# Two field blocks' exponentials added on VectorE, four groups summed on TensorE, and the first product in parts of 6, 5 and 2

### What does this kernel compute?

```python
def _cin(inputs, params):          # inputs: (512, 40, 32)
    res = inputs
    outs = []
    for wq, wk, wv, cw in params:  # two layers, cw: (1, 40*40, 200), (1, 40*200, 200)
        x0_wk = inputs * wk
        x0_wv = inputs * wv
        xi_wq = res * wq
        phi = jnp.einsum('bfk,bgk->bkfg', x0_wk, xi_wq)
        alpha = jax.nn.softmax(phi, axis=2)          # over the 40 fields f
        x = alpha * jnp.transpose(x0_wv, (0, 2, 1))[:, :, :, None]
        x = x.reshape(Bb, Kk, -1)
        out = jnp.einsum('bkc,cj->bjk', x, cw[0])
        outs.append(out)
        res = out
    return jnp.concatenate(outs, axis=1).sum(axis=-1)
...
h = jnp.concatenate([z, dense_ctx], axis=1)
h = jnp.maximum(h @ W_top1 + b_top1, 0.0)
h = jnp.maximum(h @ W_top2 + b_top2, 0.0)
y = h @ W_top3
```

### What was edited?

VectorE adds the exponentials of field blocks 0 and 1 into a new tile `e1_two`, between the second and the third normalisation. TensorE's `sums` then handles four groups and not five: the added pair, and blocks 2, 3 and 4. The sums start at block 2; the order at a step's end is block 3, the pair, block 4. The first layer's product of 13 matmuls is issued in parts of 6, 5 and 2 instead of 6 and 7, with the last two where the sum of block 0 stood, and ScalarE copies its result (`res`) after the third exponential, not before it. To make room, `best0_neg` lies in the tile `z_acc`, its computation stands one step later, and two waits guard the shared place.

```diff
--- before.py
+++ after.py
@@ -121,7 +121,6 @@
         vt = sb("vt", [P, 2 * NI, P])
         ways = [sb(f"ways{i}", [P, 3, OCT, F]) for i in range(2)]
         best0 = [sb(f"best0_{i}", [P, OCT, F]) for i in range(2)]
-        best0_neg = sb("best0_neg", [P, OCT, F])
         ends = sb("ends", [P, 2, OCT])
         wd = [sb(f"wd{i}", [P, OCT, 2, F]) for i in range(2)]
         top_d = sb("top_d", [P, OCT, 2])
@@ -137,10 +136,12 @@
         e1 = [sb(f"e1_{i}", [P, GROUPS, NI, 2 * G1]) for i in range(2)]
         inv1 = sb("inv1", [P, G1])
         inv_bc = sb("inv_bc", [P, GROUPS, 2 * G1])
+        e1_two = sb("e1_two", [P, GROUPS, 2 * G1])
         vsel = sb("vsel", [P, GROUPS, 2 * NI, K])
         pooled = sb("pooled", [P, 2, G1])
         stage = [sb(f"stage{i}", [HG, 2, F, OCT_ROWS]) for i in range(2)]
         z_acc = sb("z_acc", [P, 2, G1])
+        best0_neg = z_acc[:, :, :].rearrange("p r g -> p (r g)")[:, 0:OCT * F].rearrange("p (t f) -> p t f", f=F)
         zt = sb("zt", [HG + DENSE, 4, B])
         b1 = sb("b1", [P, H1 // P])
         b2 = sb("b2", [P, H2 // P])
@@ -223,6 +224,8 @@
         diag_ready = sem("diag_ready")
         args1_done = sem("args1_done")
         exp1_ready = sem("exp1_ready")
+        two_ready = sem("two_ready")
+        two_summed = sem("two_summed")
         sum1_done = sem("sum1_done")
         inv1_ready = sem("inv1_ready")
         inv_out = sem("inv_out")
@@ -475,9 +478,10 @@
                     dve.scalar_tensor_tensor(out=best0[o % 2][:, :, :], in0=w[:, R, :, :], scalar=0.0,
                                              in1=ends[:, 0, :].unsqueeze(2).to_broadcast([P, OCT, F]),
                                              op0=ALU.is_ge, op1=ALU.mult).then_inc(best_parts, 1)
-                o = octet_at(n, 6)
+                o = octet_at(n, 5)
                 if o is not None:
                     w = ways[o % 2]
+                    need(dve, z_folded, (n - 2) // OCT + 1)
                     dve.scalar_tensor_tensor(out=best0_neg[:, :, :], in0=w[:, R, :, :], scalar=0.0,
                                              in1=ends[:, 1, :].unsqueeze(2).to_broadcast([P, OCT, F]),
                                              op0=ALU.is_lt, op1=ALU.mult).then_inc(best_parts, 1)
@@ -521,8 +525,15 @@
                     for h in range(2):
                         dve.stream_shuffle(r1_dup[:, h, :], r1[:, :], [KH * h + k % KH for k in range(K)]).then_inc(r1_spread, 1)
                 if prev:
-                    for b in range(GROUPS):
-                        normalise(n - 1, b)
+                    normalise(n - 1, 0)
+                    normalise(n - 1, 1)
+                if tile(n):
+                    dve.wait_ge(exp1_ready, NI * n + 2)
+                    need(dve, two_summed, n)
+                    dve.tensor_tensor(e1_two[:, :, :], e1[n % 2][:, :, 0, :], e1[n % 2][:, :, 1, :], ALU.add).then_inc(two_ready, 1)
+                if prev:
+                    normalise(n - 1, 2)
+                    normalise(n - 1, 3)
                 prepare(n)
                 q = n % BLOCK_TILES - EMB_STEP
                 if tile(n) and 0 <= q < EMB_PARTS and n // BLOCK_TILES + 1 < BLOCKS:
@@ -599,11 +610,6 @@
                     exp1(n, 1)
                 if prev:
                     spread(n - 1, 1)
-                if tile(n + 2):
-                    m = n + 2
-                    act.wait_ge(res_done, m + 1)
-                    need(act, z0_done, (m - RING + OCT // 2) // OCT + 1 if m >= RING else 0)
-                    act.copy(res[:, m % RING, :], res_ps).then_inc(res_copied, 1)
                 if done:
                     m = n - 2
                     act.wait_ge(pooled_turned, m + 1)
@@ -619,6 +625,11 @@
                     relu_h1(1, 0, EARLY)
                 if here:
                     exp1(n, 2)
+                if tile(n + 2):
+                    m = n + 2
+                    act.wait_ge(res_done, m + 1)
+                    need(act, z0_done, (m - RING + OCT // 2) // OCT + 1 if m >= RING else 0)
+                    act.copy(res[:, m % RING, :], res_ps).then_inc(res_copied, 1)
                 if prev:
                     spread(n - 1, 2)
                 if n == TILES:
@@ -646,6 +657,7 @@
                     split_rows(n // BLOCK_TILES + 1, n % BLOCK_TILES - SPLIT_STEP)
 
             def copy_z(k):
+                act.wait_ge(best_ready, min(k + 1, OCTS))
                 if z0_tiles(k):
                     act.wait_ge(z0_done, k + 1)
                     act.copy(z_acc[:, 0, :], z_view[:, 0, 0:G1]).then_inc(z_copied, 1)
@@ -725,14 +737,19 @@
                 last.then_inc(args1_done, 1)
 
             def sums(m, i):
-                pe.wait_ge(exp1_ready, NI * m + i + 1)
-                if i == 0:
+                if i == 1:
+                    pe.wait_ge(two_ready, m + 1)
+                else:
+                    pe.wait_ge(exp1_ready, NI * m + i + 1)
+                if i == 2:
                     pe.wait_ge(res_copied, min(m + 3, TILES))
                 for h in range(2):
                     for b in range(GROUPS):
-                        last = pe.matmul(sum_ps[b * K:(b + 1) * K, :], sel_w[:, h, :],
-                                         e1[m % 2][:, b, i, h * G1:(h + 1) * G1],
-                                         start=i == 0 and h == 0, stop=i == NI - 1 and h == 1)
+                        part = e1_two[:, b, :] if i == 1 else e1[m % 2][:, b, i, :]
+                        last = pe.matmul(sum_ps[b * K:(b + 1) * K, :], sel_w[:, h, :], part[:, h * G1:(h + 1) * G1],
+                                         start=i == 2 and h == 0, stop=i == NI - 1 and h == 1)
+                if i == 1:
+                    last.then_inc(two_summed, 1)
                 if i == NI - 1:
                     last.then_inc(sum1_done, 1)
 
@@ -868,16 +885,17 @@
                 if here:
                     args1(n, 0)
                 if tile(n + 2):
-                    res0(n + 2, 0, TCHUNKS // 2)
+                    res0(n + 2, 0, 6)
                 if here:
                     args1(n, 1)
                 if tile(n + 2):
-                    res0(n + 2, TCHUNKS // 2, TCHUNKS)
+                    res0(n + 2, 6, 11)
                 if done:
                     turn_pooled(n - 2)
                 if here:
                     args1(n, 2)
-                    sums(n, 0)
+                if tile(n + 2):
+                    res0(n + 2, 11, TCHUNKS)
                 if k is not None:
                     fold_z(k)
                 if n == TILES:
@@ -893,7 +911,7 @@
                 z1_at(1)
                 if here:
                     args1(n, 3)
-                    sums(n, 1)
+                    sums(n, 2)
                 if prev:
                     pool1(n - 1, 1)
                 z1_at(2)
@@ -904,8 +922,8 @@
                 if prev:
                     pool1(n - 1, 2)
                 if here:
-                    sums(n, 2)
                     sums(n, 3)
+                    sums(n, 1)
                     sums(n, 4)
                 z1_at(3)
```

### What does the profiler show before the change?

The page is one execution under the profiler, slowest core; times in us unless marked ns, Lnnn a source line. Parts: engine busy times, 40 slices in busy tenths (PEclk is TensorE's granted clock), DMA queues, the critical chain, the costliest instruction groups (busy, mean ns, idle before and its releaser), DMA issues.

```text
span 2714.0 us, 87131 instructions
## 1 busy us (share of the span) xinstructions
PE 2575.2 (95%) x39316; PEld 1965.3 (72%) x39316; DVE 2008.2 (74%) x1714; ACT 1831.1 (67%) x2141; POOL 1913.1 (70%) x984
## 2 busy tenths in 40 slices
PE   0699999999999999999999999999999999999988
PEld 0577777777777777777777777777777777777765
DVE  0387887877777787877778777777877777787752
ACT  0377777677767777677777767777776776777652
POOL 7878778676778878766667878776676767767620
PEclk9899999999999999999999999999999999999998
DMA  1011233332333323323323333232322323223242
GB/s 36 21 53 58 64 87 91 91 94 81 90 91 88 96 87 86 97 85 91 89 83 94 88 95 88 84 97 86 93 87 82 93 81 101 87 82 107 86 132 97
DMA packets 136287, 231.77 MB, mean 85 GB/s; under 512 B 16635, under 2 KB 103483, under 8 KB 135916
## 3 DMA queue, kind: packets, MB, share of 16 engines
q1 hardware_dynamic: 130796, 223.56, 27.8%
q0 software_dynamic: 5120, 2.63, 0.7%
HBM read 213.02 MB, written 13.11 MB: 83 GB/s over the span
## 4 chain that ended last, share of the span: by engine, by line
PE 71%; DVE 9%; DMA 8%; ACT 6%; issue 3%; POOL 3%; ACTq 0%; POOLq 0%
PE wide L722 17%; PE bank_r L706 17%; PE bank_r L733 13%; PE bank_q L746 10%; PE wide L697 5%; DVE e L454 5%; DMA inv_bc<-inverse 4%; DMA inverse<-inv 4%; ACT e L558 4%; PE bank_z L783 3%; PE bank_q L754 2%; DVE inv L507 2%; ACT bank_i L565 2%; PE bank_q L763 2%; POOL rows L343 1%
## 5 line engine op out<-in xcount | busy, mean ns | idle before, releaser
L454 DVE TENSOR_TENSOR e<-e,bank_i 128x2000 f32<-128x2000 f32 x512 | 1145.6, 2237 | 496.7 <-ACT bank_i L565 496.1
L558 ACT ACTIVATE e<-wide 128x1600 f32<-128x1600 f32 x640 | 964.6, 1507 | 297.7 <-PE wide L722 294.0
L722 PE MATMUL wide<-xr,diag 32*128 32x200 f32 x10240 | 616.1, 354 | 35.6 <-ACT e L558 17.2
L706 PE MATMUL bank_r<-cw,x0t 128*128 128x200 f32 x3328 | 636.5, 343 | 3.3 <-ACT x0t L584 3.3
L706 PEld LDWEIGHTS bank_r<-cw,x0t 128*128 128x128 f32 x3328 | 558.1, 191 | 64.4 <-issue 60.3
L722 PEld LDWEIGHTS wide<-xr,diag 32*128 32x128 f32 x10240 | 421.3, 184 | 221.6 <-issue 113.4
L733 PE MATMUL bank_r<-e,consts 128*32 128x200 f32 x10240 | 511.3, 336 | 9.4 <-ACT res L606 8.9
L565 ACT COPY bank_i<-inv_bc 128x400 f32<-128x400 f32 x512 | 254.6, 497 | 327.8 <-DMA inv_bc<-inverse 182.2
L357 POOL TENSOR_TENSOR diag<-wd,consts 128x1280 f32<-128x1280 f32 x128 | 307.0, 2398 | 228.2 <-PE wide L722 227.5
L390 POOL TENSOR_TENSOR x_pad<-x_pad,ways 128x1600 f32<-128x1600 f32 x128 | 462.1, 3611 | 1.5 <-DVE x_pad L515 1.5
L746 PE MATMUL bank_q<-e,vsel 128*32 128x200 f32 x8192 | 447.5, 336 | 2.3 <-ACT stage L616 2.3
(11 more groups left out here) (77 smaller groups left out, 1766.5 us busy)
## 6 DMA issues: line engine op xcount, KB each, us to landing
inv_bc<-inverse SPq DMA_DIRECT2D x512, 200.0 KB, 3.2
cw<-in_cw SPq DMA_DIRECT2D x303, 312.5 KB
inverse<-inv SPq DMA_DIRECT2D x128, 100.0 KB
rows<-in_tbl,ids_sb POOLq DMA_INDIRECT x160, 2.6
e<-in_cw SPq DMA_DIRECT2D x6, 312.5 KB
x_pad<-in_cw SPq DMA_DIRECT2D x4, 312.5 KB
cw<-in_cw SPq DMA_DIRECT2D x1, 1200.0 KB
cw<-in_w SPq DMA_DIRECT2D x1, 800.0 KB
```

The source lines that it names most:

```text
L454: dve.tensor_tensor(part, part, inv_ps.unsqueeze(1).to_broadcast([P, NI, 2 * G1]), ALU.mult).then_inc(norm1_ready, 1)
L558: act.activation(e1[n % 2][:, :, i, :], wide[:, :, 0:2 * G1], ACT.Exp).then_inc(exp1_ready, 1)
L706: last = pe.matmul(res_ps, x0t[:, c, :], cw0[:, c, :], start=c == 0, stop=c == TCHUNKS - 1)
L722: last = pe.matmul(wide[:, b, h * G1:(h + 1) * G1], diag[at_b, h, i, :, :].rearrange("p k f -> p (k f)"), xr[n % 2][at_b, h, :], start=Tru ...
```

### How fast was the old version?

| what | value |
|---|---|
| median time | 2720.65 us |
| profiled execution: time, span | 2715.79 us, 2714.0 us |
| TensorE matmul busy | 2575.2 us (95%) |
| TensorE weight load busy | 1965.3 us (72%) |
| VectorE busy | 2008.2 us (74%) |
| ScalarE busy | 1831.1 us (67%) |
| GpSimd busy | 1913.1 us (70%) |
| chain that ended last, TensorE's share | 71% |
| the sums' matmuls (L733) | 10240, 511.3 us busy |
| VectorE idle ahead of 512 normalisations (L454) | 496.7 us, nearly all until ScalarE's copy (L565) |
| VectorE idle ahead of 128 reciprocals (L507) | 77.9 us, until the last sum |
| mean granted TensorE clock | 0.992 |

### What was expected?

TensorE bounds the kernel at 19.53 us a tile; VectorE's nearly as long loop grows to 20.3 us, 0.77 more, and with preparation 0.85 us a tile: 128 x 0.85 = 109 us, so 2830 us, range 2775 to 2870.

### What happened to the run time?

New time over old: 1.0294, so slower.

The kernel after took 2799.16 us (median of 4 runs, 2797.24 to 2802.30) against 2719.78 us before (4 runs, 2716.99 to 2721.22): a ratio of 1.0294, 95% interval 1.0281 to 1.0307. It is 79.4 us slower, 0.62 us for each of 128 tiles. The granted TensorE clock was 0.992 in both profiled executions, so the clock explains nothing of it.

A forecast was written before the change was run, and what follows sets the result against it.

The forecast's parts named there:

- TensorE gains 0.68 us a tile, 87 us: TensorE's sums: 16 of a tile's 80 counted sum matmuls go, 0.68 us a tile, by itself 128 x 0.68 = 87 us.
- The gain turns into waiting: TensorE's last sums follow the third normalisation's pooling in its order, so the gained 0.68 us becomes waiting for VectorE.
- The addition takes 1.8 us, and 0.43 us of waiting for GpSimd: VectorE's addition: 1.8 us estimated from 1600 elements, plus 0.43 us, GpSimd's multiplication running past the second normalisation's end.
- A clean tile takes 20.3 us: VectorE's loop between reciprocals: 17.36 us to the third normalisation's end, then 0.81 + 2.03 TensorE, about 0.1 hand-over.
- the stretch from the reciprocal to the first normalisation: Opening of VectorE's loop, including the trip out and back through DRAM: 7.79 us.
- the second normalisation with the addition and its wait: Middle of VectorE's loop, before the third normalisation: terms 2.24 + 0.43 + 1.8 us.
- 0.85 us a tile in all, 109 us: Whole kernel: growth per tile with preparation included, 128 x 0.85 = 109 us, giving 2830 us.
- the growth of a tile without preparation, 0.77 us: Clean tile: the 20.3 us loop is 0.77 us over today's tile.
- The base of 19.53 us: Tile before the change, from one VectorE reciprocal to the next, set by TensorE: 19.53 us.
- its 0.08 us: Preparation on VectorE in five tiles of eight, no longer absorbed by spare 0.93 us; whole put at 0.85, loop 0.77.
- The other way, 2634 us: Strongest opposing case: no GpSimd contention, shorter DRAM trip, TensorE keeps 87 us; faster by over 0.2% given 0.07.

### Why was the prediction right?

The forecast was 109 us more, 2830 us with a range of 2775 to 2870; measured were 79.4 us more, 2799.16 us. The direction and the path by which it came were right, the size was put too high.

The main cause: the addition stands in VectorE's loop from one reciprocal to the next, which was already nearly as long as TensorE's tile, and it costs more there than TensorE gains. With the addition taken out of the changed kernel it took 2663.17 us; with it, 2799.16 us: 136.0 us, against 71.8 us that four groups of sums in place of five gain without it. About half of those 136.0 us is the instruction's own length, and the other half its second SBUF operand, by which it and GpSimd wait for each other: with a one-operand instruction of 1.81 us in its place the kernel took 2731.95 us.

Point by point, what the prediction said and what was measured:

- **TensorE gains 0.68 us a tile, 87 us if it alone set the time.** Four groups in place of five were worth 71.8 us (2734.98 to 2663.17 us) with the addition left out. It is less than 87 us, most likely because VectorE sets the end of some tiles even then: its idle time ahead of the reciprocals fell from 103.9 to 48.2 us in that step, and it had 17% of the last chain.
- **The gain turns into waiting.** It did, wholly: with the addition kept, five groups took 2799.32 us and four took 2799.16 us.
- **The addition takes 1.8 us, and 0.43 us of waiting for GpSimd.** It took 1.817 us at best and 2.224 us on average, against 2.23 us forecast. The wait was not the same in each tile: 0.8 us in the tile where GpSimd's long multiplication ended 0.94 us after the addition's start, none at best.
- **A clean tile takes 20.3 us.** It took 20.18 and 20.19 us in two tiles in a row of the kernel after. Part of this closeness is luck, as two terms erred in opposite ways: the stretch from the reciprocal to the first normalisation was put at 7.79 us and was 7.37 in the first of them, and the second normalisation with the addition and its wait was put at 4.47 us and took 4.69.
- **0.85 us a tile in all, 109 us.** This is the step that missed in size: it was 79.4 us, 0.62 us a tile. The reciprocals of the kernel after lie (2741.4 - 125.0) / 127 = 20.60 us apart on average, those of before (2659.2 - 124.6) / 127 = 19.96 us, 0.64 us less. What was mis-sized is the growth of a tile without preparation, 0.77 us. By the start times of 96 tiles (the 17th to the 112th), the three of eight without preparation took 19.62 us on average before and 20.12 after, 0.50 us more. The base of 19.53 us, read from one tile, was 0.09 below their mean, and the forecast loop of 20.3 us was 0.18 above it: the stretch from the reciprocal to the first normalisation took 7.66 us and not 7.79, the second normalisation with the addition and its wait 4.33 and not 4.47, the rest 0.09 more than forecast. The five of eight with preparation grew by 0.73 us, from 20.16 to 20.89. So preparation did add to the growth, as the prediction had it, and more than its 0.08 us: 0.64 - 0.50 = 0.14 us a tile. It might have added more still, had not its three small two-operand instructions become shorter, from 22.2 + 20.6 + 17.4 = 60.2 us before to 15.4 + 13.4 + 7.9 = 36.7 us after; no run tested that.
- **The other way, 2634 us, if the addition met no GpSimd work and the trip through DRAM shortened by over a microsecond.** Without GpSimd in the way, by the run with one operand, the kernel is still 14 us slower than before. The trip did not shorten by a microsecond either: in the clean tile after, the first normalisation starts 7.37 us after the reciprocal, against 7.79 us in the tile read of before and 7.53 us in the tile behind that one; over 96 tiles (the 17th to the 112th) the mean is 7.67 us before and 7.66 us after.

What the prediction had not asked about: the moves that go with the change (the first product in parts, the later copy of its result, the shared place of `best0_neg`). With these alone, no addition and all five groups, the kernel took 2734.98 us, 17 us over before. They are a side cost and cannot account for the 79.4 us. No run has the addition without them, so what they cost beside it is not known.

### What carries over to other kernels?

Before work is moved from the engine that bounds the kernel to another, follow that other engine's loop from one end to the next and read how long it idles ahead of the shared point: here it was 77.9 us over 128 tiles, 0.61 us a tile, and the moved instruction was 2.2 us long and hid only 0.62 us of another wait. An instruction on VectorE with both operands in SBUF beside a busy GpSimd should be priced with GpSimd's instruction that is running when it starts, not from its element count alone. Take the terms of such a loop as means over many tiles, not from one: the stretch from the reciprocal to the first normalisation was 7.79 us in the tile that the forecast was built on, and 7.67 us on average.

### What did the runs show of the hardware?

The second SBUF operand slowed both engines, and the busy times hid it. GpSimd's busy time rose from 1913.1 to 2092.5 us in the kernel with the addition, with the same 984 instructions, and was 1912.6 us again with the one-operand instruction. Its multiplication of 200 elements took 1758 ns on average beside the addition, 614 ns before and 613 ns beside the reduction. So a rise in an engine's busy time with an unchanged list of instructions was here a sign of waiting, not of work. In one tile read from the trace the two engines took turns in the order in which their instructions started: the addition started at 1564.67 us and ended 1.67 us after GpSimd's long multiplication, which had started before it; GpSimd's next instruction started at 1565.57 us and ended 0.48 us after the addition.
